# First dense stage laid over the edge tables, in batches of four node tiles, with later passes' tables made inside the first gather pass

## What was changed

- x is loaded in three parts (tiles 0 to 7, 8 to 27, 28 to 48), the first on ScalarE's queue behind the q, k and v weights, the others on SyncE's queue between the edge lists. The statistics and roots of the layer norm are taken for each part.
- The first dense stage works in 13 batches of four tiles: one copy of hT and one of k for each batch, one copy and one store of q and v for each two tiles, with eight tiles of room for them.
- Its batches begin after the first part of x. The table steps that the first gather pass needs are called between the batches (`beside`).
- The tables that only later passes need, and the weights `w1T` and `wsT`, are made in steps 0 to 6 of the first gather pass (`late_tables`). The gathers of quad 7 wait for `keep_at`, those of quad 10 for `row_of`, since the tables lie in those slots.
- `R`, the rows of edge data, lies in `arena` and no longer in `big`, which holds k.

```diff
-D0_BANKS = (0, 1, 6, 7)
+D0_PARTS = [(0, 8), (8, 28), (28, NODE_TILES)]
+PAIRS = -(-NODE_TILES // 2)
...
+        pair = early(0, SCHUNKS, 2, P).rearrange("p (c k i) -> p c k i", c=SCHUNKS, k=2)
+        RI = early(0, CHUNKS, 3, P).bitcast(I32).rearrange("p (c k i) -> p c k i", c=CHUNKS, k=3)
+        relr = early(1792, SCHUNKS, P).rearrange("p (c i) -> p c i", c=SCHUNKS)
+        ownr = early(2688, SCHUNKS, P).rearrange("p (c i) -> p c i", c=SCHUNKS)
+        far = early(3584, SCHUNKS, P).rearrange("p (c i) -> p c i", c=SCHUNKS)
+        passed = early(4480, SCHUNKS, EXTRA).rearrange("p (c n) -> p c n", c=SCHUNKS)
+        qv_out = early(4816, 8, 2 * F).rearrange("p (k f) -> p k f", k=8)
+        step_no = early(7168, STEPS)
...
+        xrows = early(10240, 4 * P)
+        R = early(10752, CHUNKS, 4, P).rearrange("p (c k i) -> p c k i", c=CHUNKS, k=4)
+        TABLE_QUAD, R_QUAD = 7168 // (QUAD * 2 * F), 10240 // (QUAD * 2 * F)
...
+            def x_stats(part):
+
+                first, last = D0_PARTS[part]
+                v.wait_ge(s_x[part], 16 + 16 * (last == NODE_TILES))
+                for t in range(first, last):
+                    v.bn_stats(stats[:, t:t + 1, :], X[:, t:t + 1, :]).then_inc(ln0["stats"], 1)
+                v.wait_ge(ln0["stats"], last)
+                norm_stats("0" + "abc"[part], first, last)
...
+            def d0_turned(b):
+                n = size(b)
+                v.wait_ge(d0["turned"], b + 1)
+                at_least(v, d0["prod"], b - 1)
+                v.tensor_copy(hT8[:, b % 2, 0:n, :], ps[b % 2][:, 0:n * F].rearrange("p (t f) -> p t f", t=n)).then_inc(d0["hT"], 1)
+
+            def d0_k(b):
+                n = size(b)
+                v.wait_ge(d0["prod"], b + 1)
+                v.tensor_copy(K[:, b * TILES:b * TILES + n, :],
+                              ps[4 + b % 2][:, 0:n * F].rearrange("p (t f) -> p t f", t=n)).then_inc(d0["k"], 1)
...
-            v.wait_ge(s_edges, 12 * 16)
-            link(v.tensor_copy(R[:, :, 0:2, :], RI[:, :, 0:2, :]), "pairs")
...
+            x_stats(0)
+            x_scale(0)
+            beside = {0: [edge_pairs, edge_ends, lambda: x_stats(1)], 1: [lambda: x_scale(1), steps], 2: [step_windows, edge_rows],
+                      3: [step_windows_out], 4: [lambda: x_stats(2)], 5: [lambda: x_scale(2)],
+                      7: [step_rows], 8: [step_own], 9: [step_rows_out]}
+            d0_turned(0)
+            for b in range(BATCHES):
+                for more in beside.get(b, []):
+                    more()
+                if b + 1 < BATCHES:
+                    d0_turned(b + 1)
+                d0_k(b)
...
+            def late_tables(step):
+
+
+                if step == 0:
+                    link(v.tensor_scalar(passed1, step_no[0:EXTRA, 0:EDGE_TILES + 1], turn_col[0:EXTRA, 0:1], None, ALU.is_gt), "passed1")
+                    link(v.tensor_tensor(passed0[:, 0:EXTRA], turn_at[0:EXTRA, :], next_row[0:EXTRA, :], ALU.subtract))
+                    link(v.tensor_scalar(passed0[:, 0:EXTRA], passed0[:, 0:EXTRA], turn_col[0:EXTRA, 0:1], None, ALU.is_le))
+                    link(v.tensor_reduce(fewf[0:EXTRA, 7:8], passed0[:, 0:EXTRA], AX.X, ALU.add))
+                    link(v.tensor_copy(few[0:EXTRA, 1:2], fewf[0:EXTRA, 7:8]), "tiles")
+                if step in (1, 2):
+                    for c in range(CHUNKS):
+                        w = P if c < CHUNKS - 1 else CTAIL
+                        if c // 4 == step - 1:
+                            v.wait_ge(pe_prep, c + 2)
+                            link(v.tensor_copy(col[:, :, c * P:c * P + w],
+                                               ps[2 + c % 4][:].rearrange("p (k i) -> p k i", k=4)[:, 0:4:3, 0:w]), f"col{c}")
+                if step == 2:
+                    v.wait_ge(pe_prep, CHUNKS + 2)
+                    link(v.tensor_copy(col[:, :, EDGE_TILES:STEPS],
+                                       ps[5][:].rearrange("p (k i) -> p k i", k=4)[:, 0:4:3, 0:EXTRA]), "colx")
+                    link(v.scalar_tensor_tensor(col[:, 0, EDGE_TILES:STEPS], next_row[:], -float(P),
+                                                col[:, 0, EDGE_TILES:STEPS], ALU.mult, ALU.add))
+                if step == 3:
+                    v.wait_ge(pe_tab, 4)
+                    for b, a, e in ((2, 0, 512), (3, 512, EDGE_TILES + 1)):
+                        link(v.tensor_copy(wrow[:, a:e], ps[b][0:1, 0:e - a]))
+                        e = min(e, EDGE_TILES)
+                        link(v.scalar_tensor_tensor(col[:, 0, a:e], ps[b][:, 0:e - a], -float(P), col[:, 0, a:e],
+                                                    ALU.mult, ALU.add), "cols")
+                if step == 4:
+                    link(v.tensor_copy(win[:], wrow[:, 0:EDGE_TILES]))
+                    link(v.tensor_tensor(passed0[0:1, 0:EDGE_TILES], wrow[:, 1:EDGE_TILES + 1], wrow[:, 0:EDGE_TILES], ALU.is_gt))
+                    link(v.tensor_tensor(keep_at[:], passed0[0:1, 0:EDGE_TILES], wrow[:, 1:EDGE_TILES + 1], ALU.mult), "keep_at")
+                if step == 5:
+                    v.wait_ge(s_w, 16 * 4)
+                    link(v.tensor_reduce(hs[:, 0, :], wsraw.rearrange("p h c -> p c h"), AX.X, ALU.add), "wsum")
+                if step == 6:
+                    v.wait_ge(pe_prep, CHUNKS + 3)
+                    link(v.tensor_copy(w1T[:], ps[4][:, 0:F]))
+                    link(v.tensor_copy(wsT[:], ps[4][:, F:2 * F]), "weights")
...
+                if i < 7:
+                    late_tables(i)
...
+            def xadd0(b):
+                n = min(TILES, NODE_TILES - b * TILES)
+                at = X[:, b * TILES:b * TILES + n, :]
+                g.wait_ge(d0["h"], b * TILES + n)
+                g.tensor_tensor(at, at, hs8[:, b % 2, 0:n, :], ALU.add).then_inc(d0["xadd"], 1)
...
+            for b in range(BATCHES):
+                xadd0(b)
+                if 3 <= b <= 5:
+                    pairs((0, 3, 5)[b - 3], (3, 5, SCHUNKS)[b - 3])
+                if b == 6:
+                    extra_rows()
...
+                    if t == TABLE_QUAD * QUAD:
+                        g.wait_ge(dve_step, mark["keep_at"])
+                    if t == R_QUAD * QUAD:
+                        g.wait_ge(s_row_of, CHUNKS)
...
-            for p0_, p1_ in ((0, 12), (12, 24), (24, 36), (36, NODE_TILES - 1)):
-                a.dma_start(X[:, p0_:p1_, :], x[p0_ * P:p1_ * P, :].rearrange("(t p) f -> p t f", p=P)).then_inc(s_x, 16)
...
+            for j, w in enumerate((Wq, Wk, Wv)):
+                a.dma_start(wraw[:, j, :], w).then_inc(s_wqkv, 16)
+            first, last = D0_PARTS[0]
+            a.dma_start(X[:, first:last, :], x[first * P:last * P, :].rearrange("(t p) f -> p t f", p=P)).then_inc(s_x[0], 16)
...
+            def x_root(part):
+                n = "0" + "abc"[part]
+                root(n, *D0_PARTS[part])
+                a.wait_ge(dve_step, mark[f"ln{n}"])
+
+            def normed0(b):
+                for t in range(b * TILES, min(b * TILES + TILES, NODE_TILES)):
+                    for part, (first, last) in enumerate(D0_PARTS):
+                        if t == first:
+                            x_root(part)
+                    at_least(a, d0["turned"], b - 1)
+                    at_least(a, d0["xadd"], b - 1)
+                    a.activation(hs8[:, b % 2, t % TILES, :], X[:, t, :], ACT.Relu,
+                                 bias=shift[:, t:t + 1], scale=rstd[:, t:t + 1]).then_inc(d0["h"], 1)
+
+            def qv_pair(p):
+                n = min(2, NODE_TILES - 2 * p)
+                a.wait_ge(d0["pair"], p + 1)
+                slot_free(a, d0["stored"][p % TILES], p // TILES)
+                a.activation(qv_out[:, p % TILES * 2:p % TILES * 2 + n, :],
+                             ps[2 + p % 2][:, 0:n * 2 * F].rearrange("p (t f) -> p t f", t=n), ACT.Copy).then_inc(d0["qv"], 1)
+
+            normed0(0)
+            normed0(1)
+            for b in range(BATCHES):
+                for p in (2 * b, 2 * b + 1):
+                    if p < PAIRS:
+                        qv_pair(p)
+                if b + 2 < BATCHES:
+                    normed0(b + 2)
+                if b == 10:
+                    a.wait_ge(s_src_pe, 1)
+                    a.activation(src_of[:, 0:4 * P], ps[6][:], ACT.Copy).then_inc(s_src_of, 1)
...
-            for c in range(CHUNKS):
-                n = P if c < CHUNKS - 1 else CTAIL
-                for kind in range(4):
-                    ins = t.transpose(ps[c][:, kind * P:kind * P + n], R[0:n, c, kind, :], ident[0:n, 0:n])
-                ins.then_inc(pe_prep, 1)
...
+            def d0_turn(b):
+                t.wait_ge(d0["h"], b * TILES + size(b))
+                at_least(t, d0["hT"], b - 1)
+                for i in range(size(b)):
+                    ins = t.transpose(ps[b % 2][:, i * F:(i + 1) * F], hs8[:, b % 2, i, :], ident[:])
+                ins.then_inc(d0["turned"], 1)
+
+            def d0_product(b):
```

(200 more changed lines are left out.)

278 lines of the change are left out of this document (92 added, 186 removed).

## The program it belongs to

```python
h = jnp.maximum(_layernorm(x, axis=-1), 0.0)
q = (h @ Wq.T).reshape(N, H, D)          # N = 6250, H = 4, D = 32
k = (h @ Wk.T).reshape(N, H, D)
v = (h @ Wv.T).reshape(N, H, D)
scores = jnp.einsum('ehd,ehd->eh', q[src], k[dst]) * D ** (-0.5)
mx = jax.ops.segment_max(scores, dst, num_segments=N)
ex = jnp.exp(scores - mx[dst])
a = ex / jax.ops.segment_sum(ex, dst, num_segments=N)[dst]
ft = jax.ops.segment_sum(v[src] * a[:, :, None], dst, num_segments=N)
x = x + (ft.reshape(N, H * D) @ Wscale.T).reshape(N, H, IN).sum(axis=1) + h
```

## The kernel as it stood

| | us |
|---|---|
| median of 3 runs (4586.92 to 4591.31) | 4586.98 |
| the profiled execution | 4593.09 |
| span of its trace | 4591.3 |

### Its profile

The page is one execution under the profiler, slowest core; times in us unless marked ns, Lnnn a source line. Parts: engine busy times, 40 slices in busy tenths (PEclk is TensorE's granted clock), DMA queues, the critical chain, the costliest instruction groups (busy, mean ns, idle before and its releaser), DMA issues.

```text
span 4591.3 us, 69252 instructions
## 1 busy us (share of the span) xinstructions
PE 2932.5 (64%) x9820; PEld 2053.5 (45%) x9820; DVE 2404.7 (52%) x7764; ACT 1444.4 (31%) x4416; POOL 3168.7 (69%) x3355
## 2 busy tenths in 40 slices
PE   5566666666636666666677666666668666666665
PEld 4466656566523444444444444444434344444344
DVE  5577777777654444444375444444446444444444
ACT  3244444444422222222264222222223222222221
POOL 3777777777457777777633777777772677777775
PEclk8677777777655555555587555555558655555555
DMA  4555555555232222222224222222224322222222
GB/s 131 158 158 156 154 155 155 155 154 157 65 61 53 53 53 53 53 53 53 49 96 154 53 53 53 53 53 53 53 52 167 101 53 53 53 53 52 53 53 68
DMA packets 201889, 396.54 MB, mean 86 GB/s; under 512 B 60150, under 2 KB 97294, under 8 KB 201742
## 3 DMA queue, kind: packets, MB, share of 16 engines
q0 software_dynamic: 115568, 264.75, 23.1%
q1 hardware_dynamic: 77570, 126.44, 8.7%
q10 hardware_dynamic: 8604, 3.79, 0.3%
HBM read 327.24 MB, written 67.50 MB: 86 GB/s over the span
## 4 chain that ended last, share of the span: by engine, by line
PE 30%; DMA 29%; issue 15%; POOL 12%; DVE 10%; DVEq 3%; ACT 1%; SPq 0%; ACTq 0%; POOLq 0%
DMA ring<-t_d,row_of 25%; PE ps L1290 18%; POOL ring L845 7%; POOL arena L860 4%; DVE SUMS L641 3%; PE ps L1188 3%; DMA arena<-qv_d,src_of 3%; PE ps L1229 2%; PE ps L1317 2%; PE ps L1318 2%; DVE SUMS L589 2%; DVEq L581 1%; PE ps L1255 1%; DVEq L641 1%; DVE vw L570 0%
## 5 line engine op out<-in xcount | busy, mean ns | idle before, releaser
L845 POOL DMA_INDIRECT ring<-t_d,row_of x2352 | 2221.2, 944 | 867.1 <-issue 380.2
L1290 PE MATMUL ps<-ring,onehot 128*128 128x128 f32 (+1 forms) x4704 | 1853.9, 497 | 1145.9 <-DVE SUMS L641 584.7
L1290 PEld LDWEIGHTS ps<-ring,onehot 128*128 128x128 f32 x4704 | 1178.2, 311 | 1822.6 <-DVE SUMS L641 974.9
L1034 ACT ACTIVATE arena<-ring 128x128 f32 (+1 forms) x2352 | 730.3, 310 | 2251.3 <-DMA ring<-t_d,row_of 2249.7
L641 DVE TENSOR_TENSOR SUMS<-SUMS,ps 128x128 f32 (+1 forms) x2352 | 679.5, 289 | 1339.5 <-PE ps L1290 1336.9
L860 POOL DMA_INDIRECT arena<-qv_d,src_of x832 | 816.0, 981 | 257.7 <-issue 221.5
L474 DVE TENSOR_SCALAR onehot<-iota_row,col 128x128 f32<-128x128 f32 x2352 | 748.3, 319 | 350.5 <-PE ps L1290 342.0
L1188 PE MATMUL ps<-big,ring 128*128 x1664 | 353.1, 379 | 269.3 <-DVE ring L510 268.3
L1188 PEld LDWEIGHTS ps<-big,ring 128*128 128x128 f32 x1664 | 306.2, 276 | 302.9 <-issue 302.1
L1229 PE MATMUL ps<-vw,onehot 128*128 128x133 f32 x1664 | 348.7, 374 | 69.4 <-DVE SUMS L589 65.1
L962 ACT ACTIVATE onehot<-iota_row,rel_of 128x128 f32<-128x128 f32 x832 | 264.5, 389 | 375.3 <-PE ps L1229 375.3
(11 more groups left out here) (202 smaller groups left out, 1459.6 us busy)
## 6 DMA issues: line engine op xcount, KB each, us to landing
shared<-rel_d SPq DMA_DIRECT2D x208, 256.0 KB, 3.6
t_d<-arena SPq DMA_DIRECT2D x98, 512.0 KB, 2.6
ring<-t_d,row_of POOLq DMA_INDIRECT x2352, 2.5
arena<-qv_d,src_of POOLq DMA_INDIRECT x832
qv_d<-arena SPq DMA_DIRECT2D x49, 128.0 KB, 1.7
X<-in_x ACTq DMA_DIRECT2D x4, 768.0 KB
t_d<-arena SPq DMA_DIRECT2D x3, 838.5 KB, 14.9
own<-own_d SPq DMA_DIRECT2D x104, 16.2 KB
```

The costliest lines, as they stand in the source:

```text
L845: g.indirect_dma_start(ring[:, k, 0:width], None, table, bass.IndirectOffsetOnAxis(ap=row_of[:, kind, s:s + 1], axis=0)).then_inc(q["rows" ...
L1034: a.activation(where[:, bass.ds(at, 1), 0:width], ring[:, k, 0:width].rearrange("p (a f) -> p a f", a=1), ACT.Copy).then_inc(done, 1)
L1290: t.matmul(ps[k][:, 0:width], onehot[:, k, :], ring[:, k, 0:width], start=True, stop=True).then_inc(g["summed"], 1)
```

## Expected

TensorE was taken to bound the new overlapped stage: 15 + 55 + about 10 of stalls gives 80, first gather near 83 us. The sum was 4587 - 38 + 2 = 4551 us, between 4532 and 4572.

## Timing with the edit

Faster: a run takes 0.52% less time than it did.

| | before | after |
|---|---|---|
| median of 5 runs each, us | 4586.98 (4584.25 to 4591.31) | 4562.94 (4559.52 to 4567.31) |
| span of the profiled execution, us | 4591.3 | 4560.9 |
| first gather of the first pass, us | 121.69 | 94.11 |
| last gather of that pass starts, us | 1189.7 | 1163.7 |

The ratio is 0.9948, with a 95% interval of 0.9937 to 0.9958: 24 us faster, where 36 were forecast; 4562.94 us lies inside the forecast's range, 4532 to 4572. Lines moved with the change: the q and v product is now L1277, the k product L1281, the transpose L1266, the ReLU L1033, the copy of q and v out of PSUM L1040, VectorE's copies L474 (hT) and L479 (k), its score product L583, and the gather L951.

What follows compares the result with a forecast made beforehand.

Steps and rivals of the forecast that it cites:

- the start at 15 us: New dense stage: can begin when the first eight tiles are normalized, estimated at 15 us.
- the work at 55: New stage, TensorE: 63.9 us of work, less an estimated 9 moved behind the gather's start, leaves about 55.
- the term for the stalls: New stage: about 10 us for late tiles, a low clock at the start and table steps in VectorE's order.
- a cost that the forecast named for the start alone: New stage: a low clock at the start, counted within about 10 us of stalls.
- VectorE under 40 us: New stage: VectorE's 60 us falls under 40, as copies save 10 and an estimated 13 move away.
- ScalarE near 44: New stage: ScalarE's work stays near 44 us.
- The rival that VectorE's table steps stretch the stage: Both stages: table waits in VectorE's stream and gathers waiting from quad 7 eat the overlap; 4598 us, slower by over 0.2%: 0.04.
- 10 us of VectorE's time: New stage, VectorE: 98 copies of 0.29 us become 26 of at most 0.7, saving 10 us.
- some 13 us of work: VectorE: by estimate 13 us of column and window work moves away from the stretches before the first gather.
- a charge of 2: First gather steps: VectorE idles some 21 us over seven steps, against about 15 of late work; 2 us charged.
- 38 us forecast at the gather's start: First gather: goes out near 83 us instead of 121.69, which removes 38 us.

## Review

### Why the prediction was right in its direction and too large in its size

**The main cause.** The change makes the kernel 24 us faster (4586.98 to 4562.94 us) because the first dense stage runs beside the edge tables and the first gather goes out at 94.1 us, not at 121.7. With that overlap taken out again, tables and layer-norm statistics first and then the batches, the gather went out at 128.4 us and the kernel took 4593.3 us, 0.17% slower than before: as the change is written, it gains nothing without the overlap. Part of that is TensorE's clock, which fell inside nine of the batches there, by estimate 15 of the 34.3 us. And the rest of the change is not bad in itself. With ScalarE serving the batches in another order (below) the kernel took 0.9940 of the time before without the overlap and 0.9908 with it, 14.7 us apart, and the overlap moved the first gather by 14.7 us, from 91.2 to 76.5. In that order the larger part of the gain needs no overlap: 91.2 is 30.5 us sooner than 121.7, because the tables ahead of the stage are done some 22 us sooner (its first ReLU at 45.5 us, not at 67.6), in part since some are made later, and the stage itself takes 43 us, not 52.

**Why not 36 us: the missed step.** The forecast took TensorE as the bound of the new stage and added 10 us of stalls to its work. It put the start at 15 us, the work at 55 and the first gather at 83. The trace shows 11.4, 54.1 and 94.1. The start came 3.6 us sooner and the work was right, though partly by luck (below); the step that failed is the term for the stalls, 80.1 - 54.1 = 26 us and not 10. Most of it is a closed circle between two engines, which a sum of busy times does not show. ScalarE normalizes the batch after next only once it has copied out q and v of this batch; TensorE transposes that batch before it multiplies the next. So the ReLU of 1.64 us, which could run under the products, stands between them, and a batch takes 5.27 us. With ScalarE's two steps in the other order and nothing else changed, a batch without table steps takes 3.05 us, the stage 62.5 us, the first gather goes out at 76.5 us and the kernel takes 4543.1 us. The order as written costs 17.6 us at the gather: TensorE's idle time falls from 26.0 to 14.8 us, and the same 267 instructions take 47.7 us, not 54.1, at a granted clock of 0.92, not 0.87. So the 55 us forecast as work were met only because a lower clock stretched it, a cost that the forecast named for the start alone. The forecast read the dense stage before as TensorE working 47.6 of 54 us and carried that pace over, while the change had replaced ReLUs three single tiles ahead, each between two copies, by whole batches. The work of the other engines was sized fairly: VectorE under 40 us forecast and 41.8 measured, ScalarE near 44 and 35.0.

**The rival that VectorE's table steps stretch the stage.** The prediction named it as the way to 4598 us. It is not what paces the batches: with all early tables ahead of them they took 5.27 and then 6.94 us. It does act early in the stage: the third batch of tiles waits for layer-norm statistics that VectorE takes behind its first table steps, and TensorE is idle for 7.2 us there (8.2 with ScalarE's other order). The same rival had the gathers from quad 7 on wait for the late tables; they did, once, for 5.8 us.

**What batches of four are worth.** The forecast counted them as 10 us of VectorE's time, and 28.4 us of copies did fall to 17.1. That engine was not the bound, and it was no gain. As written the batches were slower, 1.32 us for each tile against 1.06. With the ReLU ahead of the copies, and tables first, the whole stage takes 43 us at full clock, against 52 before at 0.96. What decides is the order in which ScalarE serves them.

**The late tables.** The forecast moved some 13 us of work behind the gather's start for a charge of 2. Made ahead of the gather they hold it back by 13.1 us as the change stands, and by 12.1 with the ReLU ahead; inside the pass the first gather of quad 7 comes 5.5 and 5.4 us later after the first of all (40.7 against 35.2 us, 40.6 against 35.2). So they are not free there: some 5 of the 12 to 13 us are paid again, and moving them is worth 7.6 and 6.7 us at quad 7. Most of what is paid again is the hold below: without it that gather comes 36.1 us after the first. The ratios of the times say 6 and 7 us, with intervals too wide to confirm it. From first to last gather the passes took 1069.6 against 1070.8 us and 1073.4 against 1069.3; from quad 7 to the last gather the eight traces differ by up to 8 us (1027.3 to 1035.6), so single traces say little about differences of that size at the end of the pass.

**The hold at quad 7.** GpSimd waits 5.8 us for `keep_at`, which came late because the rows of quad 2 did; two stores of 48 separate words each are issued some 10 us after the first gather, just ahead of those rows. With these stores moved to the end of the pass the hold is gone. The gathers are then 4.5 us ahead at quad 7 and 4.7 at quad 75, counted from the first gather, but only 0.8 at the last, because the gathers themselves took longer (818.1 against 813.3 us for all 832). GpSimd does not wait for VectorE in place of the hold: its other waits are 0.30 us each in both traces, the same as where it waits for nothing. Whether the lead was lost by chance, or is taken back by something behind quad 75, these traces leave open.

**The sum.** 38 us forecast at the gather's start, 27.6 measured; 2 us charged in the pass, 1.6 measured; 26.0 us gained at the last gather. The median of the times says 24, with an interval of 19 to 29. That the charge in the pass came out is luck: the late tables cost 5.2 us by quad 7 (40.7 against 35.5 us after the first gather), and 3.6 us came back behind it, which is inside the differences between traces there.

### What to carry to other kernels

Before two engines are laid beside a third by their busy times, write down one turn of the loop: who waits for whom, and for which batch. Work for a coming batch belongs ahead of the copies of this one in an in-order engine's stream. And follow what the removal of a visible hold gives to the end of its stage, in more than one trace: 5.8 us of idle time here was a lead of 4.7 us for a third of the pass, and 0.8 at its end.

### What the runs showed of the hardware

- **The worth of an overlap depends on the clock.** With the batches in their circle and no table work beside them, TensorE waited 2.00 us ahead of each of ten. The first of these ran at full clock in 5.27 us; in the nine that followed the clock fell to 1.2 GHz among the products, and they took 6.94 us (0.60 and 1.06 us for the same pair of matmuls, granted clock 0.75). With the wait gone, no table work beside them either, the clock was 1.00 and a batch took 3.06 us. So the same overlap was worth 34.3 us at the gather in one order, by estimate 15 of them clock, and 14.7 in the other. The wait alone does not decide: with table work beside the batches the same 2.00 us stood ahead of batches at 0.78 and at 1.00. What else does, no run here isolates. The Trainium skill, "TensorE: Matmul & The Clock Gate", section "HAM oscillation — how this bites in real kernels", describes a related pattern, a clock that drops in the waits of a loop and is paid for again in every turn; there the waits are for DMA and the next turn starts slow. Here they are for ScalarE, the first of the nine starts at full clock (its first pair in 0.60 us), and the clock falls later in it.
- **A few words can hold up many rows.** Two stores of 48 words of 4 B each, while gathers were in flight, went with 6.8 us of waiting for the rows of one quad, and with 5.1 to 5.8 us in three other kernels that have them at the same place; with the stores elsewhere it was 0.74 us. The Trainium skill, "DMA: Bandwidth & Descriptors", section "Specifications", says that transfers below 512 B are done by read-modify-write. The runs show the delay and that it goes with the stores; what the DMA engines do in it no run here shows.
